# Attention with V stationary and P moving in two parts, in a changed order of the steps

## The chip, the cores and the metric

The kernel runs on one core of one Trainium2 chip. The metric is the device time of one launch in microseconds, the median of the runs.

## What is computed

One decoder layer on x of 2 x 1024 tokens and 256 features, in float32. The attention that the change rewrites is the first of three parts:

```python
# x = x + attn(layernorm(x));  16 heads of 64, S = 1024
q = einsum('bse,hed->bhsd', x, Wq) + bq          # k and v alike
scores = einsum('bhsd,bhtd->bhst', q, k) / sqrt(64)
scores = where(tril, scores, -inf)
out = einsum('bhst,bhtd->bhsd', softmax(scores), v)
return out.transpose(0, 2, 1, 3).reshape(B, S, 1024) @ Wo + bo
...
# x = x + cross_attention(context of 154 rows, layernorm(x), mask)
# y = layernorm(x);  x = x + gelu(y @ W1 + b1) @ W2 + b2 + top-2 of 8 experts of the same form
```

## The kernel before

**Phases.** Tokens are 16 tiles of 128 (NT), 8 (TB) in each of two batches. A prologue loads and normalizes x and keeps its transpose as xT_hi and xT_lo: a high part rounded to the type float32r (fp32r in rows of the profile) and the rest, also float32r, so that a product of f32 accuracy is made of three or two cheaper ones. Then come attention, cross-attention and feed-forward.

**A turn** of attention is one pair of heads (p, 8 of them) in one batch (b): 16 turns, two to a pass of a hardware loop, the last two written out. The list of attention() sets their order for every engine, and every engine has its own turn(), with semaphores between them. A turn has 16 steps s: row tile i = s // 2 (128 queries), head h = s % 2, so the scores of step s have (i + 1) x 128 columns. chunks says into which bank of PSUM the transposes of P go: up to four blocks of 128 in tp[0] or tp[1] by turns (s below 8), then four in tp[0] and the rest in tp[1].

TensorE in step s: waits for the exponentials of s (exp_done); transposes P (L1243); makes the scores of s + 2 (L1228, with the causal mask added at L1231); makes a slot of the next turn's projections where SLOT_OF has one for s (project, L1213; slot kinds are q, k and v halves of 512 tokens, and "turn", which transposes V's half back to token rows, L1198); and multiplies P and V of the same step (L1260): the block of P^T stationary, the 64 columns of V moving, in full f32. The product stands in acc[0] with queries on the partitions.

VectorE: copies tp[0] to probT (L708), takes the row maxima of s + 2 (L697), makes the high parts of the new q and k (high_parts, L682 and L687), and scales the product with 1 / sum into o_turn (L721). ScalarE: copies tp[1] to probT (L1043), makes the exponentials of s + 2 with their row sums (L1034), and takes projections out of acc[1] into fresh with their bias (L1028). GpSimd: the low parts of q (L556) and k (L563), and the stores of o_turn by row tiles into attention_out (L579). fresh has two buffers.

**Cross-attention** goes through tiles of 128 tokens in a software pipeline. A cycle has four quarters q, in which parts of the tile in work, of the last, of the next (near) and of the one after it (ahead) are interleaved. For the tile ahead, SyncE loads o_tile from attention_out, TensorE transposes its eight blocks in quarter 2 (L1337 and L1344), VectorE and ScalarE copy them into oT, and quarter 3 multiplies with Wo (L1355). In each quarter there are scores (L1290), products of the cross-attention (L1380 and L1384, with a sum of P's transposes through L1373), and transposes (L1364).

**Feed-forward.** The shared part and then blocks of 256 tokens for the experts: L1403 and L1417 are its multiplies, with float32r parts. The biases of all experts are loaded once (L455).

**Memory.** arena and arena_r (float32r) are two arrays of SBUF from which region() and region_r() cut buffers, which different phases use in turn.

## Time and profile before

| | |
|---|---|
| median of 3 runs | 1503.69 us (1502.04 to 1506.66) |
| the profiled execution | 1508.3 us, span 1506.5 us |
| mean granted clock of TensorE | 0.976 |
| TensorE busy | 1393.7 us, 93%, 10254 multiplies |
| weight loads of TensorE | 1263.2 us, 84% |
| VectorE busy | 1092.2 us, 72% |
| ScalarE busy | 710.0 us, 47% |
| GpSimd busy | 428.4 us, 28% |

The span is the time from the first to the last record in one profiled execution; the launch has some 2 us more. Attention lies between 57 and 792 us of the span, cross-attention up to 1113, feed-forward behind it. Busy times of overlapping multiplies are merged, so that the start of one piece to the start of the next is the surer measure of its cost. A wait is put down to the engine whose semaphore came last. The granted clock is given as a share of full speed: 1.00 stands for 2.4 GHz and 0.50 for 1.2 GHz.

### The profile page before, as it was taken

To read this page: it belongs to the slowest core of one execution; us is meant where nothing else is said; L and a number is where in the kernel's file an instruction comes from. 1 tells how busy PE (TensorE), PEld (TensorE's weight loads), DVE (VectorE), ACT (ScalarE), POOL (GpSimd) and SP (SyncE) were. 2 spreads that over 40 slices of the span, in tenths; PEclk is the share of its full clock that TensorE was granted. 3 is DMA by queue.
4 is the path that set the end of the run, shared out by engine and by line. 5 is a ranking of instruction groups with operands and counts; after the bars stand their busy time and mean duration, and the time that the engine had idled before them with its cause. 6 is when DMAs were issued, how large, how long until landed. Compare 5 with 4: busy or idle time off the path is not lost.

```text
span 1506.5 us, 31505 instructions
## 1 busy us (share of the span) xinstructions
PE 1393.7 (93%) x10254; PEld 1263.2 (84%) x10254; DVE 1092.2 (72%) x2535; ACT 710.0 (47%) x1557; POOL 428.4 (28%) x473
## 2 busy tenths in 40 slices
PE   4799999999999999999997999999959999999997
PEld 2588888888888888888886888888849999999997
DVE  5766776667766676666765878888665688888888
ACT  2344544444444454444443444444333566666652
POOL 3643553435543354433410001000117000000025
PEclk9999999999999999999998999999859999999999
DMA  7200000000000000000011111110052576666754
GB/s 224 74 24 12 12 23 10 23 10 10 23 10 23 10 18 16 10 12 11 13 43 47 45 39 40 40 39 25 12 185 98 178 227 222 214 218 213 222 164 141
DMA packets 88216, 112.32 MB, mean 75 GB/s; under 512 B 21459, under 2 KB 74983, under 8 KB 88039
## 3 DMA queue, kind: packets, MB, share of 16 engines
q1 hardware_dynamic: 80230, 92.81, 19.9%
q0 software_dynamic: 7936, 18.89, 4.0%
q8 instruction: 28, 0.46, 0.1%
q14 instruction: 22, 0.17, 0.0%
HBM read 82.83 MB, written 28.84 MB: 74 GB/s over the span
## 4 chain that ended last, share of the span: by engine, by line
PE 70%; DVE 17%; issue 6%; ACT 2%; POOL 2%; DMA 1%; SPq 0%; DVEq 0%; ACTq 0%
PE acc L1260 16%; PE acc L1417 10%; PE sc L1403 10%; PE sc L1228 7%; PE tp L1243 6%; PE acc L1213 6%; PE acc L1355 4%; DVE arena_r L687 3%; DVE arena L708 2%; PE acc L1384 2%; POOL x_sorted L615 2%; PE sc L1290 1%; PE tp L1364 1%; DVE arena L697 1%; DVE arena L772 1%
## 5 line engine op out<-in xcount | busy, mean ns | idle before, releaser
L1034 ACT ACTIVATE arena<-sc,arena 128x128 f32<-128x128 f32 (+7 forms) x256 | 189.7, 741 | 324.1 <-DVE arena L697 323.9
L1260 PEld LDWEIGHTS acc<-arena 128*128 128x128 f32 x2304 | 283.0, 191 | 57.0 <-DVE arena L708 26.4
L1260 PE MATMUL acc<-arena 128*128 128x64 f32 x2304 | 297.2, 274 | 32.5 <-DVE arena L708 16.2
L697 DVE TENSOR_REDUCE arena<-sc 128x1 f32<-128x128 f32 (+7 forms) x256 | 193.3, 755 | 59.6 <-PE sc L1231 59.3
L1228 PE MATMUL sc<-arena_r 128*128 128x512 f32 (+3 forms) x768 | 200.4, 369 | 0.0
L1417 PE MATMUL acc<-arena_r 128*128 128x256 f32 x1488 | 189.4, 288 | 5.3 <-DVE arena_r L919 5.3
L721 DVE TENSOR_SCALAR arena<-acc,arena 128x64 f32<-128x64 f32 x256 | 72.7, 284 | 163.5 <-PE acc L1260 159.6
L1417 PEld LDWEIGHTS acc<-arena_r 128*128 128x128 f32 x1488 | 184.4, 196 | 5.5 <-issue 5.5
L563 POOL TENSOR_TENSOR arena_r<-arena,arena_r 64x512 fp32r<-64x512 f32 x128 | 163.2, 1275 | 62.9 <-DVE arena_r L687 57.3
L1128 ACT ACTIVATE arena<-sc,b1T 128x256 f32<-128x256 f32 x248 | 104.1, 471 | 155.9 <-PE sc L1403 142.5
L1243 PE MATMUL tp<-ident,arena 128*128 128x128 f32 x1152 | 169.4, 274 | 1.3 <-ACT arena L1034 1.3
L579 POOL DMA_DIRECT2D attention_out<-arena x128 | 70.3, 549 | 291.1 <-DVE arena L721 283.4
L1243 PEld LDWEIGHTS tp<-ident,arena 128*128 128x128 f32 x1152 | 136.9, 153 | 1.5 <-issue 1.5
L1403 PE MATMUL sc<-arena_r 128*128 128x256 f32 x1104 | 136.2, 283 | 0.0
L1228 PEld LDWEIGHTS sc<-arena_r 128*128 128x128 f32 x768 | 125.8, 191 | 10.8
L1403 PEld LDWEIGHTS sc<-arena_r 128*128 128x128 f32 x1104 | 134.1, 192 | 0.0
L708 DVE COPY arena<-tp 128x512 f32<-128x512 f32 (+1 forms) x192 | 119.1, 620 | 9.3 <-PE tp L1243 0.9
L1213 PE MATMUL acc<-xT_hi,arena_r 128*128 128x512 f32 x384 | 115.9, 424 | 3.5 <-ACT arena L1028 2.1
L622 POOL DMA_INDIRECT arena<-y_sorted,dest x32 | 31.8, 994 | 299.7 <-DMA y_sorted<-arena 290.3
L1043 ACT ACTIVATE arena<-tp 128x128 f32<-128x128 f32 (+1 forms) x192 | 83.4, 434 | 60.6 <-PE tp L1243 59.3
L556 POOL TENSOR_TENSOR arena_r<-arena,arena_r 64x512 fp32r<-64x512 f32 x64 | 82.3, 1286 | 66.7 <-DVE arena_r L682 64.8
L919 DVE TENSOR_TENSOR arena_r<-arena,arena_r 128x512 fp32r<-128x512 f32 x124 | 86.5, 697 | 4.3
(194 smaller groups left out, 2316.6 us busy)
## 6 DMA issues: line engine op xcount, KB each, us to landing
arena<-in_L_ffn_exp_w_dram SPq DMA_DIRECT2D x23, 1024.0 KB, 5.5
arena<-in_L_ffn_exp_w_dram SPq DMA_DIRECT2D x46, 512.0 KB, 3.8
attention_out<-arena POOLq DMA_DIRECT2D x128, 64.0 KB, 1.9
arena<-attention_out SPq DMA_DIRECT2D x16, 512.0 KB, 3.7
x_sorted<-zero_rows SPq DMA_DIRECT2D x46, 128.0 KB, 2.3
arena<-x_sorted SPq DMA_DIRECT2D x23, 256.0 KB, 3.7
y_sorted<-arena SPq DMA_DIRECT2D x23, 256.0 KB, 5.4
x_sb<-in_x_dram SPq DMA_DIRECT2D x4, 512.0 KB, 6.2
```

The costliest lines, as they stand in the source:

```text
L563: i = pool.tensor_tensor(k_lo[b][h][rows, at], fresh[k % 2][own, :], k_hi[b][h][own, at].bitcast(F32), ALU.subtract)
L697: v.tensor_reduce(neg_max[:, s % 2:s % 2 + 1], sc[:, (s % 2) * 1024:(s % 2) * 1024 + n], AX.X, ALU.max, negate=True).then_inc(max_done, 1)
L708: v.tensor_copy(probT[s % 2][:, t0:t0 + m, :].rearrange("p a b -> p (a b)"), tp[0][:, 0:m * P]).then_inc(turned_taken[0], 1)
L919: v.tensor_tensor(h_lo[:, at, :], h_raw[k % 2], h_hi[:, at, :].bitcast(F32), ALU.subtract).then_inc(h_ready, 1)
L1034: act.activation(prob[s % 2][:, 0:n], sc[:, (s % 2) * 1024:(s % 2) * 1024 + n], ACT.Exp, bias=neg_max[:, s % 2:s % 2 + 1], accum_out=row_s ...
L1128: y = act.activation(h_raw[k % 2][:, i, :], sc[:, k * 512 + i * BLK:k * 512 + (i + 1) * BLK], ACT.Gelu, bias=b1T[:, ds(first_bias + 2 * k ...
L1213: mm = pe.matmul(acc[1][:], w[:, kind, c, :], x[:, c, tokens], start=(i == 0), stop=(i == len(terms) - 1))
L1228: pe.matmul(sc[:, at + n0:at + n0 + w], q_parts[b][h][:, i * P:(i + 1) * P], k[b][h][:, n0:n0 + w], start=(r == 0), stop=(r == 1 and not l ...
L1243: tr = pe.transpose(tp[k][:, r * P:(r + 1) * P], prob[h][:, (t0 + r) * P:(t0 + r + 1) * P], ident[:])
L1260: mm = pe.matmul(acc[0][:, 0:DH], probT[h][:, r, :], v_pair[b][:, r, h * DH:(h + 1) * DH], start=(r == 0), stop=(r == i))
L1403: mm = pe.matmul(sc[:, k * BLK:(k + 1) * BLK], w[:, c, at], x(c), start=(i == 0), stop=(i == len(terms) - 1))
L1417: mm = pe.matmul(acc[tt][:, 0:D], h[:, k, rows], w[:, k, :], start=(k == 0 and i == 0), stop=(k == FJ - 1 and i == 2))
```

## The change

**Products of P and V.** weigh_values replaces L1260. A unit n is a pair of row tiles (256 queries) and one head: 8 units in a turn, one after the even and one after the odd step of the pair. Blocks of V are stationary (128 columns wide: the high part of one head beside its low part, v_parts, made by VectorE in value_parts), and P^T moves, its high part (probT_hi, cast by ScalarE) and its low part (probT_lo, subtracted by VectorE), in 256 columns of queries, or 128 for the last block. All are float32r. The product stands in acc[0] with the head's 64 rows twice, from V's high and low part; ScalarE copies the second (lower_output) and VectorE adds the first (take_output) into o_turn, which now has features on the partitions and tokens in the columns.

**Order.** In a step TensorE now makes the scores of s + 2 first, then a unit, then the transposes, then the slot of projections. Units stand at steps 4, 5, 8, 9, 12 and 13, two steps behind the last transposes that they need; the last two of a turn stand at steps 0 and 1 of the next. VectorE takes the maximum before the low parts. The slots stand at even steps, and the weights' parts at step 13 (SPLIT_AT) in place of 12. The first turn is written out and the loop runs over turns 1 to 12.

**Sums.** 1 / sum is one reciprocal a turn (L721 is gone). At step 2 of the next turn TensorE transposes it, ScalarE copies it, and SyncE writes it to row_inverses in HBM and reads it back spread over all partitions (inv_b). GpSimd multiplies the whole o_turn with it at step 8 (scale_turn), and SyncE stores o_turn in one transfer of 512 KB, where GpSimd had issued eight.

**Parts of q and k.** GpSimd makes the high parts as well as the low ones (parts); high_parts on VectorE is gone.

**Cross-attention and behind it.** attention_out lies transposed, so SyncE loads oT directly; the eight transposes and two copies for a tile go. o_turn and inv_b lie in x_sb, so x is loaded again; w_pair and fresh lie in wo_sb, which is loaded when attention's projections are over. The experts' biases b2_all also lie in wo_sb and are loaded behind the first expert's weights. x3_rows and y_got lie in context and wo_sb. arena has 7238 words in place of 12288, arena_r 26112 in place of 13824.

```diff
+        w_pair = wo_flat[:, 0:3 * C * P].rearrange("p (k c e) -> p k c e", k=3, c=C)
+        fresh = [wo_flat[:, 3 * C * P + i * S // 2:3 * C * P + (i + 1) * S // 2] for i in range(2)]
+        x_halves = [x_sb[:, i * TB // 2:(i + 1) * TB // 2, :].rearrange("p a d -> p (a d)") for i in range(4)]
+        o_turn, inv_b = x_halves[0::2], x_halves[1::2]
...
+        probT_hi, probT_lo = [[region_r(TB, 2 * P) for _ in range(2)] for _ in range(2)]
+        v_parts = [region_r(TB, 2 * P) for _ in range(2)]
...
-        SPLIT_AT = 12
+        SLOT_OF = {2 * i: i for i in range(8)}
+        SPLIT_AT = 13
+        SCALE_AT = 8
+        PV_UNITS = TB
+        UNIT_OF = {s: i for i, s in enumerate((4, 5, 8, 9, 12, 13))}
+        UNIT_BEHIND = {0: PV_UNITS - 2, 1: PV_UNITS - 1}
...
+            with loop(0, NP - 2) as p:
+                turn(p, 1, True, True, True)
+                turn(p + 1, 0, True, True, True)
...
+            def spread_inverses(t, b):
+                sp.wait_ge(inv_rows_ready, t + 1)
+                sp.dma_start(inv_dram[b], inv_rows[b][0:2 * TB, :]).then_inc(inv_stored, 16)
+                sp.wait_ge(inv_stored, t * 16 + 16)
+                sp.wait_ge(o_scaled, t - 1 + FREE_2)
+                for h in range(2):
+                    sp.dma_start(inv_b[b][half_rows[h], :].rearrange("d (i s) -> d i s", s=P),
+                                 inv_dram[b].rearrange("(i h) s -> h i s", h=2)[h].partition_broadcast(DH)
+                                 ).then_inc(inv_in, 16)
...
+                sp.dma_start(oT[u], o_dram.rearrange("r d t -> d r t")[:, :, ds(t * P, P)]).then_inc(o_staged[u], 16)
...
+            sp.dma_start(b2_all[:], eb2.rearrange("e d -> (e d)").partition_broadcast(P)
+                         .rearrange("p (e d) -> p e d", d=D)).then_inc(b2_in, 16)
...
-                    if not isinstance(t, int) or t * QK + k > 0:
...
+                for h in range(2):
+                    i = pool.tensor_copy(hi[h][own[h], at], new[own[h], :])
+                if what == "k":
+                    i.then_inc(k_hi_own, 1)
...
-                                               q_parts[b][h][own, at].bitcast(F32), ALU.subtract)
-                    i.then_inc(lo_ready, 1)
+                        i = pool.tensor_copy(hi[h][other[h], at], new[own[h], :])
...
                     for h in range(2):
-                        own = half_rows[h]
-                        for rows in half_rows:
...
+                    pool.wait_ge(k_lo_own, nth)
+                for h in range(2):
...
+            def scale_turn(t, b):
+                pool.wait_ge(inv_in, t * 32 + 32)
+                pool.wait_ge(o_taken, t * PV_UNITS + PV_UNITS + FREE)
+                pool.tensor_tensor(o_turn[b], o_turn[b], inv_b[b], ALU.mult).then_inc(o_scaled, 1)
...
+                at = v_parts[b][:, half * 4:half * 4 + 4, :].rearrange("p j (g d) -> p j g d", d=DH)
+                step(v.tensor_copy(at[:, :, 0::3, :], new))
+                v.tensor_tensor(at[:, :, 1:3, :], new, at[:, :, 0::3, :].bitcast(F32), ALU.subtract).then_inc(v_taken, 1)
...
+            def low_probabilities(it, s):
+                i, h = s // 2, s % 2
+                for k, t0, m in chunks[s]:
+                    v.wait_ge(hi_taken[k], it * FILLS + fills[s][k])
+                    at = slice(i % 2 * P, (i % 2 + 1) * P)
+                    v.tensor_tensor(probT_lo[h][:, t0:t0 + m, at], tp[k][:, 0:m * P].rearrange("p (a b) -> p a b", b=P),
+                                    probT_hi[h][:, t0:t0 + m, at].bitcast(F32), ALU.subtract).then_inc(turned_taken[k], 1)
+            def take_output(it, b, n):
+                own, _ = unit_rows(n)
+                v.wait_ge(o_low_done, it * PV_UNITS + n + 1)
+                if n == 0:
+                    v.wait_ge(o_stored, it * 16 - 16 + 16 * FREE_2)
+                v.tensor_tensor(o_turn[b][own, n // 2 * 2 * P:(n // 2 + 1) * 2 * P], acc[0][own, 0:2 * P], o_low[own, :],
+                                ALU.add).then_inc(o_taken, 1)
...
-                    step(v.reciprocal(row_inv[:, s:s + 1], row_sum[:, s:s + 1]))
-                    v.wait_ge(pv_done, it * STEPS + s + 1)
-                    if s == 0:
-                        v.wait_ge(o_free, it + FREE_2 - 1)
-                    v.tensor_scalar(o_turn[b][:, s // 2, (s % 2) * DH:(s % 2 + 1) * DH],
-                                    acc[0][:, 0:DH], row_inv[:, s:s + 1], None, ALU.mult).then_inc(o_taken, 1)
+                    low_probabilities(it, s)
+                    if behind and s in UNIT_BEHIND:
+                        take_output(it - 1, 1 - b, UNIT_BEHIND[s])
+                    if s in UNIT_OF:
+                        take_output(it, b, UNIT_OF[s])
+                    if next_turn and s in SLOT_OF:
+                        value_parts(it + 1, 1 - b, SLOT_OF[s])
...
+            def high_probabilities(it, s):
+                i, h = s // 2, s % 2
+                for k, t0, m in chunks[s]:
+                    act.wait_ge(turned[k], it * FILLS + fills[s][k])
+                    act.activation(probT_hi[h][:, t0:t0 + m, i % 2 * P:(i % 2 + 1) * P],
+                                   tp[k][:, 0:m * P].rearrange("p (a b) -> p a b", b=P), ACT.Copy).then_inc(hi_taken[k], 1)
+            def lower_output(it, n):
+                own, other = unit_rows(n)
+                act.wait_ge(pv_done, it * PV_UNITS + n + 1)
+                act.activation(o_low[own, :], acc[0][other, 0:2 * P], ACT.Copy).then_inc(o_low_done, 1)
...
+                    if behind and s in UNIT_BEHIND:
+                        lower_output(it - 1, UNIT_BEHIND[s])
+                    if s in UNIT_OF:
+                        lower_output(it, UNIT_OF[s])
+                    high_probabilities(it, s)
                     if s + 2 < STEPS:
-                        softmax(it, s + 2)
...
+            def weigh_values(it, b, n):
+                pair_of, h = n // 2, n % 2
+                if n == 0:
+                    pe.wait_ge(v_taken, it * HALVES + HALVES)
+                    after(pe, inv_rows_ready, it)
+                pe.wait_ge(o_taken, it * PV_UNITS + n + FREE)
+                for k in range(2):
+                    pe.wait_ge(turned_taken[k], it * FILLS + fills[4 * pair_of + 2 + h][k] + FREE)
+                last = 2 * pair_of + 1
+                for r in range(last + 1):
+                    cols = slice(0 if r < last else P, 2 * P)
+                    for part in (probT_hi, probT_lo):
+                        mm = pe.matmul(acc[0][:, cols], v_parts[b][:, r, h * P:(h + 1) * P], part[h][:, r, cols],
+                                       start=(r == 0 and part is probT_hi), stop=(r == last and part is probT_lo))
+                mm.then_inc(pv_done, 1)
+            def turn_inverses(it, b):
+                pe.wait_ge(inv_ready, it + 1)
+                pe.wait_ge(o_taken, it * PV_UNITS + PV_UNITS + FREE)
+                pe.transpose(acc[0][0:2 * TB, 2 * P:3 * P], row_inv[b], ident[:]).then_inc(inv_turned, 1)
...
-                    i, h = s // 2, s % 2
+                    h = s % 2
                     pe.wait_ge(exp_done, it * STEPS + s + 1)
+                    if s + 2 < STEPS:
+                        scores(it, b, s + 2)
+                    elif next_turn:
+                        scores(it + 1, 1 - b, s + 2 - STEPS)
+                    if behind and s in UNIT_BEHIND:
+                        weigh_values(it - 1, 1 - b, UNIT_BEHIND[s])
+                    if s in UNIT_OF:
+                        weigh_values(it, b, UNIT_OF[s])
...
+                    if behind and s == INVERT_AT:
+                        turn_inverses(it - 1, 1 - b)
...
-                    if s == 0:
...
-                    for k, t0, m in chunks[s]:
-                        pe.wait_ge(turned_taken[k], it * FILLS + fills[s][k] + FREE)
-                        for r in range(t0, t0 + m):
-                            mm = pe.matmul(acc[0][:, 0:DH], probT[h][:, r, :], v_pair[b][:, r, h * DH:(h + 1) * DH],
-                                           start=(r == 0), stop=(r == i))
-                    mm.then_inc(pv_done, 1)
...
                         for r in range(J):
-                            mm = pe.matmul(acc[1][:, 0:D], oT[:, r, :], wo_sb[:, r, :], start=(r == 0), stop=(r == J - 1))
+                            mm = pe.matmul(acc[1][:, 0:D], oT[ahead.odd][:, r, :], wo_sb[:, r, :], start=(r == 0), stop=(r == J - 1))
                         mm.then_inc(y_done, 1)
```

**TensorE, steps 13 and 14 of a turn**, before: the transposes of step 13, the scores of step 15, a slot, the products of step 13, and the transposes of step 14 with the first scores of the next turn behind them. Bank tp[0] takes the first four transposes of a step, tp[1] the others. "x" counts multiplies as the program issues them (an f32 one of L1260 has two records in the profile); ISA and REGISTER_ALU are waits and register work.

```order
L1243 MATMUL tp<-ident,arena 128x128 x7
L1228 MATMUL sc<-arena_r 128x512 x4
L1231 MATMUL sc<-causal,identb 128x128
L1196 REGISTER_ALU
L1198 MATMUL acc<-ident,arena 128x128 x4
L1258 REGISTER_ALU
L1260 MATMUL acc<-arena 128x64 x7
L1238 REGISTER_ALU
L1243 MATMUL tp<-ident,arena 128x128 x8
L1222 ISA
L1228 MATMUL sc<-arena_r 128x128 x2
L1231 MATMUL sc<-causal,identb 128x128
```

After, from the end of the unit of step 13:

```order
L1340 MATMUL acc<-arena_r 128x256 x10
L1340 MATMUL acc<-arena_r 128x128 x2
L1365 REGISTER_ALU
L1367 MATMUL tp<-ident,arena 128x128 x7
L1354 REGISTER_ALU
L1315 ISA
L1321 MATMUL sc<-arena_r 128x128 x2
L1324 MATMUL sc<-causal,identb 128x128
L1365 REGISTER_ALU
L1367 MATMUL tp<-ident,arena 128x128 x8
L1289 REGISTER_ALU
L1291 MATMUL acc<-ident,wo_sb 128x128 x4
```

Between the transposes of steps 13 and 14 stood a slot and products; now only three short multiplies stand there, and the slot has moved behind the transposes of step 14.

**GpSimd, one k slot of the next turn**, before: four subtractions of 64 partitions and 512 columns, and the store of a row tile.

```order
L552 REGISTER_ALU
L563 TENSOR_TENSOR arena_r<-arena,arena_r 64x512 x4
L578 REGISTER_ALU
L579 ISA
L579 DMA attention_out<-arena 128x128
```

After:

```order
L606 REGISTER_ALU
L611 CAST arena_r<-wo_sb 64x512 x2
L614 ISA
L617 CAST arena_r<-wo_sb 64x512 x2
L619 REGISTER_ALU
L622 TENSOR_TENSOR arena_r<-wo_sb,arena_r 64x512 x2
L626 TENSOR_TENSOR arena_r<-wo_sb,arena_r 64x512 x2
```

Four casts from fresh (in wo_sb) stand ahead of the four subtractions, and the store is gone from the queue.

**TensorE, quarter 2 of a tile of cross-attention**, before:

```order
L1290 MATMUL sc<-arena_r 128x308 x2
L1293 MATMUL sc<-arena,identb 128x308
L1373 MATMUL acc<-ident,arena 128x128
L1337 MATMUL tp<-ident,arena 128x128 x4
L1344 MATMUL acc<-ident,arena 128x128 x4
L1380 MATMUL acc<-v_rest,arena 128x68
L1384 MATMUL acc<-v_main,arena 128x17 x4
```

After:

```order
L1406 MATMUL sc<-arena_r 128x308 x2
L1409 MATMUL sc<-arena,identb 128x308
L1477 MATMUL acc<-ident,arena 128x128
L1484 MATMUL acc<-context,arena 128x68
L1488 MATMUL acc<-context,arena 128x17 x4
```

The eight transposes that stood between L1373 and the products are gone.

## Rows read from the trace of the kernel before

**Rows 1.** Windows: stretch, length; PE, PEld, DVE, ACT, POOL busy; PEclk, DMA, GB/s.

```profile
57.00:792.00 735.00, 702.48 (x5129) 618.87 (x5128) 499.18 (x1181) 344.35 (x797) 308.47 (x314) 1.00 0.06 16
792.00:1113.00 321.00, 289.01 (x1963) 252.55 (x1962) 241.35 (x696) 133.23 (x300) 27.91 (x51) 0.94 0.13 40
...
200.00:400.00 200.00, 191.69 (x1383) 167.97 (x1383) 136.62 (x328) 94.11 (x218) 91.34 (x91) 1.00 0.05 15
```

**Rows 2.** One line's instructions: VectorE's copies of the biases, one a turn.

```profile
L703 DVE COPY bias_now<-bias_qkv x14: 157/163/171, 103.7 to 708.3; 128x3 f32 x13, 128x3 f32<-128x3 f32 x1
```

**Rows 3.** TensorE's timeline late in a turn: start, busy us, engine, line, tile, count.

```profile
366.02 1.18 PE L1213 MATMUL acc<-xT_hi,arena_r 128*128 128x512 f32 x4
...
367.50 1.45 PE L1260 MATMUL acc<-arena 128*128 128x64 f32 x12
368.79 0.93 PE L1243 MATMUL tp<-ident,arena 128*128 128x128 f32 x7
369.48 1.17 PE L1228 MATMUL sc<-arena_r 128*128 128x512 f32 x4
...
370.56 1.73 PE L1260 MATMUL acc<-arena 128*128 128x64 f32 x14
372.12 0.93 PE L1243 MATMUL tp<-ident,arena 128*128 128x128 f32 x7
```

**Rows 4.** TensorE's timeline in feed-forward.

```profile
1178.33 5.92 PE L1403 MATMUL sc<-arena_r 128*128 128x256 f32 x48
1184.09 0.60 PE L1425 MATMUL tp<-ident,arena 128*128 128x128 f32 x4
```

**Rows 5.** Page, part 5: group xcount, busy, mean ns, idle before and releaser.

```profile
L1034 ACT ACTIVATE arena<-sc,arena 128x128 f32<-128x128 f32 (+7 forms) x256 | 189.7, 741 | 324.1 <-DVE arena L697 323.9
...
L1260 PE MATMUL acc<-arena 128*128 128x64 f32 x2304 | 297.2, 274 | 32.5 <-DVE arena L708 16.2
L697 DVE TENSOR_REDUCE arena<-sc 128x1 f32<-128x128 f32 (+7 forms) x256 | 193.3, 755 | 59.6 <-PE sc L1231 59.3
```

**Rows 6.** Groups by form: ScalarE's copy and VectorE's subtraction of 512 columns.

```profile
L1043 ACT ACTIVATE arena<-tp 128x512 f32<-128x512 f32 x48 | 28.6, 597 | 41.2 <-PE tp L1243 41.2
...
L927 DVE TENSOR_TENSOR arena_r<-tp,arena_r 128x512 fp32r<-128x512 f32 x23 | 15.7, 685 | 5.5 <-ACT arena_r L1137 5.5
```

**Rows 7.** Groups by form on GpSimd, whole span.

```profile
L563 POOL TENSOR_TENSOR arena_r<-arena,arena_r 64x512 fp32r<-64x512 f32 x128 | 163.2, 1275 | 62.9 <-DVE arena_r L687 57.3
...
L511 POOL TENSOR_SCALAR_AFFINE_SELECT lower<-ones 128x128 f32<-128x128 f32 x1 | 0.3, 292 | 0.1
...
L514 POOL TENSOR_SCALAR_AFFINE_SELECT head_of<-ones 128x8 f32<-128x8 f32 x1 | 0.2, 192 | 0.1
```

**Rows 8.** TensorE's timeline in cross-attention, two tiles; brackets: idle before, releaser.

```profile
1055.58 0.44 PE L1380 MATMUL acc<-v_rest,arena 128*128 128x68 f32 x2 [0.18 <-DVE arena L792]
...
1071.86 0.27 PE L1373 MATMUL acc<-ident,arena 128*128 128x128 f32 x1
1073.25 0.44 PE L1380 MATMUL acc<-v_rest,arena 128*128 128x68 f32 x2 [1.12 <-DVE arena L792]
...
1074.78 0.53 PE L1290 MATMUL sc<-arena_r 128*128 128x308 f32 x2
...
1075.19 0.78 PE L1290 MATMUL sc<-arena_r 128*128 128x308 f32 x2
```

**Rows 9.** A window of 8 us in cross-attention, columns as in rows 1.

```profile
1075.00:1083.00 8.00, 8.00 (x42) 6.96 (x40) 3.97 (x11) 3.60 (x9) 0.58 (x1) 0.57 0.05 16
```

**Rows 10.** GpSimd's timeline in the prologue, first and last low parts.

```profile
33.42 2.77 POOL L556 TENSOR_TENSOR arena_r<-arena,arena_r 64x512 fp32r<-64x512 f32 x2 [9.99 <-DVE arena_r L682]
...
47.29 5.40 POOL L563 TENSOR_TENSOR arena_r<-arena,arena_r 64x512 fp32r<-64x512 f32 x4 [0.43 <-DVE arena_r L687]
```

**Rows 11.** TensorE's timeline in the prologue, the first scores.

```profile
54.38 0.59 PE L1228 MATMUL sc<-arena_r 128*128 128x128 f32 x2
```

**Rows 12.** SyncE's timeline: the biases of the experts.

```profile
1108.54 5.71 SPq L455 DMA_DIRECT2D arena<-in_L_ffn_exp_b_dram  x1
```

More of the change, by code:

```diff
@@ L219, in decoder_layer @@
         yb = region(TT, D)
-        b2_all = region(NE, D)
-        x3_rows = region(NT, D)
-        place[0] -= NT * D
-        y_got = [region(RING, D) for _ in range(2)]
+        y_got = [context[:, 0:RING * D].rearrange("p (t d) -> p t d", d=D), wo_sb[:]]
+        x3_rows = y_got
+        b2_all = wo_sb
         place_r[0] = 0
@@ L736, in counted_loop @@
                 with v.Fori(first, end) as p:
-                    step.loop(p, NB * STEPS)
+                    step.loop(p, NB * HALVES)
                     yield p
```

318 lines of the change are left out of this document (157 added, 161 removed).

## The prediction, made before the changed kernel had run

> **What bounds the kernel now.** I read the stages first [rows 1]. Attention fills 735 of the 1506.5 us, and TensorE is busy in 702.5 of them at the full clock; cross-attention takes 321 us, with TensorE busy in 289; feed-forward has the rest. The change rewrites attention, so its turn is the unit to price. The copy of the biases opens turns 1 to 14, from 103.7 to 708.3 us [rows 2]: 13 turns in 604.6 us, **46.5 us each**. Between 200 and 400 us TensorE idles 8.3 us in 4.3 turns, 1.9 us a turn [rows 1], and VectorE, ScalarE and GpSimd are busy 68, 47 and 46%. So a turn is TensorE's work plus 1.9 us of waits, and I read that work piece by piece, each from its start to the next piece's start [rows 3]: in a late step 12 to 14 multiplies of P and V, each 0.108 to 0.111 us; 7 transposes in 0.69 us, 0.099 each; the scores of 1024 columns in 1.08 us; a projection in 1.48 us.
>
> **Products of P and V.** A turn has 36 tiles of P for each of two heads, and each f32 multiply is two instructions: 144 in a turn (2304 over 16 turns [rows 5]). At 0.111 us: 16.0 us. The new form has P^T, split in a high and a low part, moving with 256 columns behind 128 stationary ones: 2 parts x 2 heads x (2 + 4 + 6 + 8) = 80 instructions, 16 of them with 128 columns. The nearest rows are the feed-forward multiplies of the same type and 256 columns, each with its own weights: 48 in 5.76 us, 0.120 us each [rows 4]. 80 x 0.120 = 9.6 us. Gain: 16.0 - 9.6 = **6.4 us a turn**. Bounds from other sizes: at the 0.099 of a transpose's 128 columns 8.1 us would be saved, at the 0.247 of a projection's 512 columns 3.8 lost. I take 6.4, since rows 4 have the very shape. One transpose of the inverses is added, 0.1 us.
>
> **Waits of TensorE.** Before, the multiplies stood in the step of their own transposes and waited for the copy of P^T. Now they are two steps late, so this wait (nearly all of the 1.9 us) goes. What is late next is the transpose bank: transposes of a step may start only when ScalarE has copied the bank's high part and VectorE has then formed the low part. That is a loop: 0.60 us of ScalarE and 0.69 us of VectorE for 512 columns [rows 6], and about 0.5 us around them (the record of the last transpose ends 0.24 us after the next piece's start [rows 3], the rest is an estimate for three hand-overs): **1.8 us**. Small steps alternate banks and are safe. From step 8 on both banks are used in every step, and what TensorE has between two uses decides: from step 9 to 10 the scores (1.06 us, so 0.7 is missing); 10 to 11 0.1 missing; 11 to 12 0.3, since VectorE also makes V's parts there; 12 to 13 a projection and a unit, nothing missing; 13 to 14 only next turn's scores of 128 columns (0.7 us, 1.1 missing); 14 to 15 0.55 missing. Sum 2.75 us. The turn is 46.5 - 6.4 - 1.9 + 2.75 + 0.1 = 41.05, and 41.2 with the boundaries of the units.
>
> Is another engine then the bound? ScalarE: exponentials 189.7 us over 16 turns, 11.9; all 24 copies of P^T, half of them of 512 columns, some 10; projections and outputs 6: 28 us of 41. VectorE: maxima 193.3 us over 16, 12.1 [rows 5]; low parts 11; outputs and V's parts 5: 28 us. Both are covered on average; where they are late is the 2.75 above. GpSimd now does the high parts too. A subtraction of 64x512 takes 1.28 us [rows 7]. No copy of that size is in the trace. Its one-input operations grow from 192 ns at 8 columns to 292 at 128 [rows 7], 0.83 ns a column, which makes 0.61 us at 512; the bound above is the subtraction's 1.28 us. At 0.61 a q slot is 2 x 0.61 + 2 x 1.31 + 0.3 = 4.1 us and a k slot 8.2 us, with the scaling (2.3) and the weights (0.9 a turn) 28 us. The queue runs: q0 from 4.6 us after the turn's start to 8.8, q1 9.4 to 13.6, k0 to 21.8, k1 to 30.0, scaling to 32.3. ScalarE reaches the first V projection at 21.8 us, just when k0 frees its buffer; so the cover is there, but nothing is left over. SyncE gets the stores and the loads of the inverses, with 20 us to spare for each.
>
> **The clock.** Steps 13 to 15 become 5.5 us of transposes, waits and tiny score multiplies, with no product of P and V between. When cross-attention had such a stretch the clock fell: TensorE waited 1.12 us at 1072.1, and the same multiplies took 0.78 instead of 0.55 us from 1075.19 on [rows 8]; from 1075 to 1083 the granted clock was 0.57 of full speed, some 7 us at 1.2 instead of 2.4 GHz [rows 9]. Price in a turn: between 0 (in the 735 us of attention the clock never fell) and 3.4 us (7 us at 1.2 GHz in place of 2.4). I take 1.0. The turn is **42.2 us**, 4.3 less than now. The Trainium skill (TensorE: Matmul & The Clock Gate, Part 4) says that transposes do not count as busy time for the clock. By that rule the clock falls in nearly every turn, which is rival (b). The trace leans against it: in earlier tiles transposes filled the gap of 1072.1, and the clock held [rows 8].
>
> **Outside the turns.** Fifteen turns: 15 x 4.3 = 64 us less. The last turn (37.8 us, 754.8 to 792.6) has no projections to hide the bank loop; its multiplies save 6.4, the loop costs about 6.5, the clock 2, and the last two units, 3.8 us, now follow it: **+5 us**. Prologue: GpSimd forms low parts from 33.42 to 52.69 and TensorE starts scores at 54.38 [rows 10, 11]; with high parts in the same queue it needs 2 x 4.1 + 2 x 8.2 = 24.6 us from 32.5: **+5 us**. Start of cross-attention: eight transposes and their copies before the first output product go: **-3 us**. Its steady tiles: per tile 8 transposes (0.87 us of TensorE) go, but they filled a wait. After them TensorE still waited 0.18 us for VectorE's copy, at 1055.58; in a tile that has none it waited 1.12 us for the same copy, to 1073.25 [rows 8]. So **nothing** is gained there, and the longer waits cost some clock: +2. Experts: the 1 MB of biases, issued in 5.71 us [rows 12], is now loaded behind the first expert's weights, where VectorE waits for it: +1.5 (0 to 5). Sum: -64 + 5 + 5 - 3 + 2 + 1.5 = **-54 us**. The profiled execution took 1508.3 us (span 1506.5), 4.6 above the median 1503.7. 1508.3 - 54 = 1454; on the median's scale **1450 us**.
>
> **Rivals.** (a) The bank loop is overlapped better and the clock never falls: the waits are 1.5 us a turn, the turn 39.9, 15 x 6.6 = 99 us less, +9 around: 1414. For it: full clock throughout attention. Against: VectorE and ScalarE are in order and the loop has both.
> (b) The clock falls once in each turn for 7 us, and in a third of the cross tiles: turn 44.6, 28 us less, last turn +7, tiles +8, others +3: 1494. For it: rows 8 and 9. Against: dense scores and projections stand close on either side.
> (c) Slower: GpSimd's copies cost what its subtractions cost, 1.28 us. Then k0 ends at 26.2 us, ScalarE stands 4.4 us at the first V projection with the exponentials behind it, and TensorE behind these: turn 46.6; the prologue grows by 8 more, the last turn and the rest as above: 1504 + 20 = 1524. It costs from anything above 0.61 on, since k0 has no room, and crosses to slower at about 1.1 us a copy. Against: the slope of the one-input rows [rows 7].
> (d) The chain of ScalarE and VectorE is longer than walked, by 3 us a turn: 1495.
>
> **Numbers.** Forecast 0.58, with its own range 1425 to 1475; (a) 0.15, (b) 0.14, (c) 0.07, (d) 0.06. The range 1410 to 1495 leaves out (c) and the tails. A measurement can tell 0.3% (4.5 us) from no change: faster 0.90, same 0.03, slower 0.07.
>
> **What the next profile would show.** The distance of two bias copies: 42 us. The products of P and V: 1280 instructions at 0.12 us. TensorE waiting for VectorE's low part in steps 9, 13 and 14, 2.7 us a turn. GpSimd casts of 64x512 at 0.61 us. The granted clock within attention a little under 1. Cross-attention unchanged in length within 5 us, with a 1.1 us wait a tile. Wrong would be: a turn of over 45 us, ScalarE waiting for GpSimd, or a shorter cross-attention tile.

## The result, and the profile after it

| | before | after |
|---|---|---|
| median | 1504.3 us | 1449.0 us (1444.5 to 1450.2, 4 runs) |
| ratio, 95% interval | | 0.9624 (0.9607 to 0.9642) |
| profiled execution, span | 1508.3, 1506.5 us | 1448.7, 1447.1 us |

The change takes 55 us off the median, and the forecast was 1450. The two spans differ by 59.4 us, since the profiled execution of before was 4 us above its median. By stage, with the forecast beside it, from landmarks of TensorE:

| stretch | before | after | difference | forecast |
|---|---|---|---|---|
| start to first scores | 54.4 | 58.0 | +3.6 | +5 |
| 15 turns | 700.4 | 622.4 | -78.0 | -64 |
| last turn, to the first product with Wo | 40.4 | 44.0 | +3.6 | +2 |
| cross-attention, to the first multiply of feed-forward | 318.4 | 330.1 | +11.7 | +2 |
| feed-forward | 392.9 | 392.6 | -0.3 | +1.5 |

The last turn begins one turn behind the last copy of the biases (639.1 + 41.3 = 680.4 us); cross-attention runs from 724.4 us to the first multiply of feed-forward at 1054.5, before from 795.2 to 1113.6. So the good total holds two misses of opposite sign, +9.7 us in cross-attention and -14 in the turns. Windows of the profile after, columns as in rows 1:

```profile
60.50:639.10 578.60, 535.09 (x3641) 460.18 (x3642) 416.09 (x755) 423.60 (x1002) 361.79 (x356) 0.99 0.10 28
...
724.40:1054.50 330.10, 283.53 (x1830) 245.26 (x1829) 231.75 (x680) 124.12 (x286) 29.94 (x51) 0.90 0.15 46
...
200.00:400.00 200.00, 184.79 (x1269) 159.07 (x1268) 144.53 (x264) 146.10 (x346) 123.88 (x122) 1.00 0.10 30
```

VectorE's copies of the biases, one a turn as in rows 2:

```profile
L784 DVE COPY bias_now<-bias_qkv x15: 101/104/157, 60.5 to 639.1; 128x3 f32 x12, 128x3 f32<-128x3 f32 x3
```

Fourteen turns in 578.6 us are **41.3 us a turn** (46.5 before, forecast 42.2). TensorE is busy in 535.1 of them, 38.2 a turn, and idle 3.1. The granted clock is 1.00 from 200 to 400 us, and what is below it in the first window is the end of a fall that began in the prologue. Between 200 and 400 us GpSimd's busy time has gone from 91 to 124 us and ScalarE's from 94 to 146 [rows 1]. The page's groups:

```profile
L762 DVE TENSOR_TENSOR arena_r<-tp,arena_r 128x512 fp32r<-128x512 f32 (+3 forms) x384 | 202.0, 553 | 131.7 <-ACT arena_r L1116 125.7
...
L1367 PE MATMUL tp<-ident,arena 128*128 128x128 f32 x1152 | 179.4, 282 | 38.3 <-DVE arena_r L762 38.3
...
L1340 PE MATMUL acc<-arena_r 128*128 128x256 f32 (+1 forms) x1280 | 176.5, 285 | 4.8 <-DVE x_sb L771 4.8
...
L611 POOL CAST arena_r<-wo_sb 64x512 fp32r<-64x512 f32 x128 | 77.9, 608 | 173.7 <-ACT wo_sb L1102 160.5
```

1280 instructions replace 2304 [rows 5]; the wait has moved from the products to the transposes (38.3 us, for VectorE's low part), and the cast that no row of before showed takes 608 ns. TensorE's timeline, one turn:

```profile
640.90 2.09 PE L1340 MATMUL acc<-arena_r 128*128 128x256 f32 x16
642.83 0.30 PE L1367 MATMUL tp<-ident,arena 128*128 128x128 f32 x1
...
644.63 0.27 PE L1348 MATMUL acc<-ident,arena 128*16 128x128 f32 x1 [0.86 <-DVE x_sb L771]
...
662.11 0.88 PE L1367 MATMUL tp<-ident,arena 128*128 128x128 f32 x6 [0.52 <-DVE arena_r L762]
...
664.61 0.88 PE L1367 MATMUL tp<-ident,arena 128*128 128x128 f32 x6 [0.31 <-DVE arena_r L762]
...
674.53 1.12 PE L1367 MATMUL tp<-ident,arena 128*128 128x128 f32 x8 [0.84 <-DVE arena_r L762]
...
676.61 1.25 PE L1367 MATMUL tp<-ident,arena 128*128 128x128 f32 x8 [0.27 <-DVE arena_r L762]
```

Sixteen multiplies of a unit in 1.93 us are 0.121 each. The transposes of steps 10, 11, 14 and 15 wait, as the loop of the banks has it. The wait at 644.63 was in no sum: the transpose of the inverses shares the bank acc[0] with the last unit, which VectorE has not taken yet. Three of the waits between 105 and 640 us (engine, tile and line; the releaser; us in total, times, longest):

```profile
PE tp L1367 <- DVE arena_r L762: 29.8, 52, 0.9
...
ACT wo_sb L1102 <- POOL arena_r L626: 14.0, 13, 1.1
...
PE acc L1348 <- DVE x_sb L771: 10.1, 13, 0.9
```

**The start of cross-attention.** TensorE's and GpSimd's timelines:

```profile
724.44 3.69 PE L1459 MATMUL acc<-wo_sb,arena 128*128 128x256 f32 x16
735.13 0.69 PE L1416 MATMUL tp<-ident,arena 128*128 128x128 f32 x2 [7.00 <-DVE arena L880]
```

```profile
730.94 2.34 POOL L635 TENSOR_TENSOR x_sb<-x_sb 128x1024 f32<-128x1024 f32 x1 [35.17 <-DMA x_sb<-row_inverses]
...
734.14 0.55 POOL L669 TENSOR_TENSOR arena<-arena,power 128x1 f32<-128x1 f32 x1 [0.18 <-POOL arena L657]
```

The power of tile 0's normalization stands behind the scaling of the last turn, which waits for the inverses from HBM. Before, the same place looked so:

```profile
795.23 5.38 PE L1355 MATMUL acc<-wo_sb,arena 128*128 128x256 f32 x16 [0.94 <-DVE arena L823]
803.88 0.44 PE L1300 MATMUL tp<-ident,arena 128*128 128x128 f32 x2 [3.26 <-DVE arena L803]
```

The wait was 3.26 us, but behind a product of 5.38 us in place of 3.69. From the start of the product to the transposes it was 8.65 us and is now 10.69, so the start is 2.0 us longer, and not the 3.7 by which the waits differ. From the first product with Wo to the second it has gone from 15.3 to 16.5 us, 1.2 of the 11.7 us.

**Two later tiles**, TensorE's timeline:

```profile
850.09 0.44 PE L1484 MATMUL acc<-context,arena 128*128 128x68 f32 x2 [1.05 <-DVE arena L869]
...
853.48 4.68 PE L1459 MATMUL acc<-wo_sb,arena 128*128 128x256 f32 x16
...
869.39 0.44 PE L1484 MATMUL acc<-context,arena 128*128 128x68 f32 x2 [1.12 <-DVE arena L869]
...
872.18 3.62 PE L1459 MATMUL acc<-wo_sb,arena 128*128 128x256 f32 x16
```

Each tile now has a wait of 1.0 to 1.1 us there. Before, it stood at 816.62 and at 1073.25 [rows 8], in tiles without transposes in that quarter. Between 740 and 999 us there are 14 such waits, and behind six of them the clock falls to its lower level: the product with Wo takes 4.68 us in place of 3.62. From the second to the last product with Wo, 14 tiles, the period is 18.45 us, where it was 17.71: another 10.4 of the 11.7 us. The time at the lower level in cross-attention has gone from 42 to 66 us.

### The profile page after: what moved, and what is told of

The parts are those of the page before. It is cut to its first block, busy times and chain, and to the rows that moved or that the text cites. A ratio compares the mean times of both kernels' runs of the same rounds, so it can differ in the third digit from the quotient of the medians.

```text
span 1447.1 us, 28634 instructions
## 1 busy us (share of the span) xinstructions
PE 1292.6 (89%) x9118; PEld 1158.7 (80%) x9118; DVE 1047.4 (72%) x2183; ACT 835.1 (58%) x1877; POOL 517.9 (36%) x553
## 4 chain that ended last, share of the span: by engine, by line
PE 55%; POOL 15%; DVE 14%; issue 7%; ACT 6%; DMA 1%; SPq 0%; DVEq 0%; ACTq 0%; POOLq 0%
PE acc L1521 11%; PE sc L1507 11%; PE acc L1340 8%; POOL arena_r L626 6%; PE acc L1306 5%; PE tp L1367 4%; PE acc L1459 4%; POOL arena_r L622 3%; PE sc L1321 3%; ACT arena_r L1116 3%; DVE arena_r L762 3%; PE acc L1488 2%; POOL x_sorted L680 2%; POOL arena_r L611 2%; PE sc L1406 2%
## 5 line engine op out<-in xcount | busy, mean ns | idle before, releaser
L762 DVE TENSOR_TENSOR arena_r<-tp,arena_r 128x512 fp32r<-128x512 f32 (+3 forms) x384 | 202.0, 553 | 131.7 <-ACT arena_r L1116 125.7
L1367 PE MATMUL tp<-ident,arena 128*128 128x128 f32 x1152 | 179.4, 282 | 38.3 <-DVE arena_r L762 38.3
L1116 ACT ACTIVATE arena_r<-tp 128x512 fp32r<-128x512 f32 (+3 forms) x384 | 176.3, 490 | 29.9 <-PE tp L1367 24.8
L1521 PEld LDWEIGHTS acc<-arena_r 128*128 128x128 f32 x1488 | 184.5, 196 | 5.5 <-issue 5.5
L1340 PE MATMUL acc<-arena_r 128*128 128x256 f32 (+1 forms) x1280 | 176.5, 285 | 4.8 <-DVE x_sb L771 4.8
L626 POOL TENSOR_TENSOR arena_r<-wo_sb,arena_r 64x512 fp32r<-64x512 f32 x128 | 164.3, 1283 | 8.8
L1340 PEld LDWEIGHTS acc<-arena_r 128*128 128x128 f32 x1280 | 162.6, 192 | 5.5 <-DVE x_sb L771 5.5
L611 POOL CAST arena_r<-wo_sb 64x512 fp32r<-64x512 f32 x128 | 77.9, 608 | 173.7 <-ACT wo_sb L1102 160.5
L687 POOL DMA_INDIRECT context<-y_sorted,dest x16 | 16.2, 1012 | 295.5 <-DMA y_sorted<-arena 291.0
L1165 ACT ACTIVATE arena<-route 128x512 f32<-128x512 f32 x64 | 40.5, 632 | 113.2 <-DVE route L851 113.2
L1102 ACT ACTIVATE wo_sb<-acc,bias_now 128x512 f32<-128x512 f32 x96 | 66.0, 688 | 54.6 <-POOL arena_r L626 32.1
L1123 ACT ACTIVATE arena<-acc 64x256 f32<-64x256 f32 x128 | 48.4, 378 | 77.2 <-PE acc L1340 76.1
```

The lines of the kernel that those rows point to most:

```text
L611: i = pool.tensor_copy(hi[h][own[h], at], new[own[h], :])
L626: i = pool.tensor_tensor(lo[h][other[h], at], new[own[h], :], hi[h][own[h], at].bitcast(F32), ALU.subtract)
L762: v.tensor_tensor(probT_lo[h][:, t0:t0 + m, at], tp[k][:, 0:m * P].rearrange("p (a b) -> p a b", b=P), probT_hi[h][:, t0:t0 + m, at].bitca ...
L1116: act.activation(probT_hi[h][:, t0:t0 + m, i % 2 * P:(i % 2 + 1) * P], tp[k][:, 0:m * P].rearrange("p (a b) -> p a b", b=P), ACT.Copy).the ...
L1340: mm = pe.matmul(acc[0][:, cols], v_parts[b][:, r, h * P:(h + 1) * P], part[h][:, r, cols], start=(r == 0 and part is probT_hi), stop=(r = ...
L1367: tr = pe.transpose(tp[k][:, r * P:(r + 1) * P], prob[h][:, (t0 + r) * P:(t0 + r + 1) * P], ident[:])
```

## The experiments

Each is one edit of the changed kernel, or in 10 to 12 several together, against runs of the kernel before on the same chip (their medians lie between 1504.3 and 1505.6 us).

**1. Two projections one step later.**

```diff
-        SLOT_OF = {2 * i: i for i in range(8)}
+        SLOT_OF = {0: 0, 2: 1, 4: 2, 6: 3, 9: 4, 10: 5, 13: 6, 14: 7}
```

> The two V projections of the next turn move from steps 8 and 12 to steps 9 and 13, everything else as in the changed kernel (1449.0 us, turn 41.3 us). Theory A, the loop of the transpose banks is what TensorE waits for late in a turn: the waits ahead of the transposes of steps 10 and 14 (0.52 and 0.84 us in the turn at 640 us) are filled by a projection, and steps 9 and 13 still have scores and a unit between their transposes; the turn falls by 1.2 to 1.4 us, fifteen turns by 18 to 21 us: about 1430 us. Theory B, GpSimd or the chain of ScalarE and VectorE sets the length of a turn, and TensorE's waits only show its spare time: they come back at other steps, 1445 to 1450 us.

Measured: 1452.7 us, ratio 0.9647 (0.9631 to 0.9663), 41.7 us a turn. Its waits of TensorE, 105 to 640 us:

```profile
PE acc L1340 <- DVE x_sb L771: 27.9, 26, 1.1
...
PE tp L1367 <- DVE arena_r L762: 8.1, 12, 1.0
```

Of the wait at the transposes 21.7 us went, as theory A had it, but 27.9 us of another came: units 3 and 5 (steps 9 and 13) now stand 1.5 us behind the unit before them, with no projection between, and wait for VectorE to take the one before out of acc[0]. So the kernel is not faster. A projection covers one of two loops, by where it stands: the one of the transpose banks or the one of acc[0]. (Giving units the two halves of the bank by turns was not tried: the Trainium skill, PSUM — Partial Sum Buffer, Terms, has TensorE's write and another engine's read of one bank and quadrant at the same time as a collision. No run here shows it.)

**2. The transpose of the inverses one step later.**

```diff
-        INVERT_AT = 2
+        INVERT_AT = 3
```

> The transpose of the inverses moves from step 2 to step 3 (INVERT_AT), everything else as in the changed kernel. It now stops TensorE for 0.86 us in every turn, until VectorE has taken the unit of step 1. Theory A: one step later this is done, and the wait goes: 15 x 0.85 = 13 us less, about 1436 us. Theory B: the bank acc[0] is shared, so the unit of step 4 then waits for ScalarE's copy of the inverses for as long: 1446 to 1450 us.

Measured: 1451.4 us, ratio 0.9647 (0.9629 to 0.9665). Theory B holds. The wait at L1348 is gone, and this one has come, once a turn:

```profile
PE acc L1340 <- ACT arena L1128: 13.7, 12, 1.2
```

**3 and 4. Something in cross-attention's wait.** The fourth has seven multiplies of 256 columns in place of the eight transposes.

```diff
+                elif q == 2 and ahead.real:
+                    if near.real:
+                        pe.wait_ge(xn2_low, near.t + 1)
+                    for r in range(4):
+                        pe.transpose(tp[1][:, r * P:(r + 1) * P], ident[:], ident[:])
+                    for r in range(4):
+                        pe.transpose(tp[1][:, r * P:(r + 1) * P], ident[:], ident[:])
```

> Eight transposes of a constant, whose results nobody reads, are put back into quarter 2 of the cross-attention tiles, where the old kernel had its transposes of the attention output. Cross-attention grew by 11.7 us with the change (first product with Wo to first multiply of feed-forward: 318.4 before, 330.1 after) while its work shrank. Theory A, the clock: the transposes had filled a wait of TensorE, and without them the clock falls more often (65.8 us at half clock in cross-attention against 41.8 before). Then the stretch shrinks by some 10 us with them: 1439 us, and the time at half clock falls to about 42. Theory B, something else made the tile longer (the transposed loads, the order on SyncE): the transposes only cost, between 0 and 14 x 0.87 us: 1449 to 1461 us.

> As the run before, but with seven plain multiplies of 256 columns (0.84 us by the 0.120 of the attention units) in place of the eight transposes, results read by nobody. If the clock is the cause and any work of TensorE holds it, both runs come out alike, near 1439 us. If only multiplies hold it and transposes do not, this one is at 1439 and the run with transposes at 1449 or more. If the clock is not the cause, both are at 1449 to 1461 us.

Measured: 1439.0 us with transposes, ratio 0.9556 (0.9539 to 0.9573), and 1437.3 us with multiplies, 0.9558 (0.9536 to 0.9580). Adding idle work made the kernel 10 to 12 us faster. A tile with transposes:

```profile
862.80 0.60 PE L1452 MATMUL tp<-ident 128*128 128x128 f32 x4
863.24 0.60 PE L1454 MATMUL tp<-ident 128*128 128x128 f32 x4
864.09 0.44 PE L1491 MATMUL acc<-context,arena 128*128 128x68 f32 x2 [0.25 <-DVE arena L869]
```

Windows over all but the last tiles, of the changed kernel, of the third experiment and of the fourth:

```profile
725.00:999.00 274.00, 242.41 (x1598) 209.79 (x1597) 199.34 (x581) 106.02 (x245) 25.59 (x44) 0.94 0.15 45
```

```profile
726.00:990.50 264.50, 244.57 (x1722) 214.85 (x1721) 199.47 (x581) 105.84 (x245) 25.77 (x44) 0.98 0.16 47
```

```profile
725.00:991.00 266.00, 245.78 (x1707) 216.04 (x1706) 199.46 (x581) 105.77 (x245) 25.45 (x43) 0.97 0.16 46
```

The stretch from the first product with Wo to feed-forward is 318.5 us with the transposes, as before the change, and the period of a tile 17.64; the time at the lower level in it falls from 66 to 38 us. Theory A holds, and the two fillings act alike. The profiled execution of the fourth took 1443.5 us, 6 above its median, and has one fall of the clock more than the third's, at 750 us, which is the 0.97 against 0.98. The Trainium skill (TensorE: Matmul & The Clock Gate, Part 4) says of a transpose that it doesn't count as TensorE being busy in the same way. Here the granted clock is 0.98 with transposes in the wait and 0.97 with multiplies in it, so for this gap the trace does not show that difference.

**5. The last scaling behind the first power.**

```diff
             attention(turn, pool.Fori)
-            scale_turn(TURNS - 1, 1)
...
                     pool.tensor_tensor(ln2_r, ln2_var, power[:, 0:1], ALU.pow).then_inc(rstd2_done, 1)
+                    if ahead.j is None and ahead.n == 0:
+                        scale_turn(TURNS - 1, 1)
```

> Only the scaling of the very last turn moves in GpSimd's program: behind its first power of cross-attention (tile 0) instead of ahead of it. In the changed kernel it waits there for the inverses to come back from HBM (35.2 us idle, then 2.34 us of work, 730.94 to 733.3), the power of tile 0 stands behind it and starts at 734.14, VectorE waits 3.65 us for it, and TensorE 7.00 us to 735.13; in the kernel before TensorE waited 3.26 us there. Theory: the place in GpSimd's queue costs 3.3 to 3.7 us, and one or two falls of the clock behind it; without it 1443 to 1446 us. Rival: the loads of x and of the outputs, which stand behind the scaled output on SyncE, then come later and stop the tiles instead: 1448 to 1450 us.

Measured: 1444.5 us, ratio 0.9599 (0.9586 to 0.9613). The interval overlaps a little with the changed kernel's (0.9607 to 0.9642), so that a gain of some 4 us is likely and its size uncertain. TensorE and GpSimd, in the fastest of its executions:

```profile
733.56 0.69 PE L1417 MATMUL tp<-ident,arena 128*128 128x128 f32 x2 [5.92 <-DVE arena L881]
```

```profile
730.50 0.55 POOL L668 TENSOR_TENSOR arena<-arena,power 128x1 f32<-128x1 f32 x1 [6.34 <-DVE arena L842]
731.02 2.34 POOL L635 TENSOR_TENSOR x_sb<-x_sb 128x1024 f32<-128x1024 f32 x1
```

The median is in the forecast range, but the wait itself shrinks by only 1.1 us, to 5.92: the power now waits 6.34 us for VectorE's chain of the residual. The rest comes behind the second product with Wo, where the period of a tile is 18.18 us in place of 18.45, 3.8 us in 14 tiles, with less time at the lower level of the clock (48 us in cross-attention in place of 66).

**6. More casts on GpSimd.**

```diff
+                if what == "k":
+                    for h in range(2):
+                        pool.tensor_copy(lo[h][own[h], at], new[own[h], :])
+                    for h in range(2):
+                        pool.tensor_copy(lo[h][other[h], at], new[own[h], :])
```

> GpSimd makes four casts more of 64x512 in each of the two k slots (0.61 us each, into buffers that are overwritten), as if a cast cost twice as much: 4.9 us more a turn. It tests how much room its queue has, which the prediction put at none. Theory A, no room: ScalarE waits 2.4 us longer at the first V projection and about as much at the second, TensorE behind it: the turn grows by 2.4 to 4.9 us, the whole by 36 to 73 us: 1485 to 1522. Theory B, a part of the wait is absorbed by the two steps of distance: 1455 to 1480 us.

Measured: 1508.3 us, ratio 1.0019 (1.0005 to 1.0033), 45.0 us a turn. ScalarE's wait, and what it does to TensorE 2.5 us later, from two timelines, and a window:

```profile
586.63 0.69 ACT L1107 ACTIVATE wo_sb<-acc,bias_now 128x512 f32<-128x512 f32 x1 [3.69 <-POOL arena_r L631]
```

```profile
589.12 1.12 PE L1372 MATMUL tp<-ident,arena 128*128 128x128 f32 x6 [3.21 <-DVE arena_r L767]
```

```profile
200.00:400.00 200.00, 177.62 (x1172) 153.27 (x1171) 131.97 (x244) 134.71 (x322) 135.24 (x150) 0.96 0.10 28
```

Theory A holds: 4.9 us of work more make the turn 3.7 longer, and the whole gain of the change is gone. Eight casts more on twelve are as much work as casts of 1.02 us, though all of it stands in the k slots. ScalarE's wait is 2.6 us longer than the 1.1 of the changed kernel. With a wait of 3.2 us in it every turn now has a fall of the clock, about 3.5 us long (7 in two of eleven turns), where the changed kernel, whose TensorE waits 0.9 us at most in these turns, has none. By an estimate, 3.5 us at half the clock cost 1.7 us, so nearly half of the 3.7 us is the clock and not the queue.

**7. A short low part.** From the second turn on it leaves out seven eighths of the low part of P.

```diff
+                    w = P if isinstance(it, int) and it == 0 else 16
+                    some = slice(i % 2 * P, i % 2 * P + w)
```

> From the second turn on VectorE subtracts only 16 of every 128 columns of the low part of P (the rest is left from the first turn), so an operation of 512 columns in the loop of the transpose banks falls from 0.69 to a fraction of it; TensorE's work is unchanged. What it leaves out is the low part itself, only the time is of interest. Theory A, the loop of the banks is a bound by itself: TensorE's 2.2 us a turn behind the low part (29.8 us between 105 and 640 us) go, 15 x 2.2 = 33 us less: 1416 us. Theory B, another chain (the single bank of the products, ScalarE) takes over at once: 1435 to 1449 us.

Measured: 1419.1 us, ratio 0.9425 (0.9411 to 0.9440), 39.7 us a turn. Theory A holds, three us short of its number, of which part is luck: the fifteen turns give 24 us, not 33, and the last turn and cross-attention the other 6. VectorE's operation behind each bank is the bound of the late steps. Between 105 and 640 us a wait for it of 12.3 us is left, where it was 29.8:

```profile
PE tp L1369 <- DVE arena_r L764: 12.3, 30, 0.9
```

**8. Units one step late.**

```diff
-        UNIT_OF = {s: i for i, s in enumerate((4, 5, 8, 9, 12, 13))}
+        UNIT_OF = {s: i for i, s in enumerate((3, 4, 7, 8, 11, 12))}
```

> The first six units of a turn stand one step behind the transposes that they need (steps 3, 4, 7, 8, 11 and 12) instead of two; nothing else is changed. Between the transposes and the unit lie then only the scores of one step, 0.7 to 1.2 us, where ScalarE's copy and VectorE's low part need 1.8 us by the prediction. Theory A, the distance of two steps is what removed the wait of the products: each of six units waits 0.5 to 1 us, 3 to 6 us a turn: 1490 to 1535 us. Theory B, the transposes' own wait for the same engines shrinks by as much: 1449 to 1465 us.

Measured: 1496.6 us, ratio 0.9934 (0.9916 to 0.9953), 44.4 us a turn. The size is theory A's. The waits seem to tell of another cause:

```profile
PE acc L1340 <- DVE x_sb L771: 34.7, 36, 1.0
...
PE acc L1340 <- DVE arena_r L762: 3.5, 12, 0.3
```

Over 12 turns the units wait 3.5 us for their P^T and 34.7 for the bank of the products: moved by one step, three pairs of units lost the projection between them. But a wait is put down to what came last, and here the two come close together. In the second unit of a pair:

```profile
624.74 1.02 DVE L762 TENSOR_TENSOR arena_r<-tp,arena_r 128x512 fp32r<-128x512 f32 x2 [0.56 <-ACT arena_r L1116]
625.68 0.40 DVE L771 TENSOR_TENSOR x_sb<-acc,arena 64x256 f32<-64x256 f32 x1
```

```profile
626.32 1.61 PE L1340 MATMUL acc<-arena_r 128*128 128x256 f32 x12 [1.04 <-DVE x_sb L771]
```

VectorE's L762 is the low part that this unit needs, done at 625.76, and the taking of the unit before it is done at 626.08. With the bank free the unit would still wait some 0.7 us for its own P^T. By an estimate from this turn, the distance of one step costs about 2 of the 3.1 us a turn by itself, as theory A has it, and the shared bank the rest. The run does not separate the two.

**9 and 10. The bank set free earlier**, alone and with the slots of experiment 1:

```diff
-                    low_probabilities(it, s)
                     if behind and s in UNIT_BEHIND:
                         take_output(it - 1, 1 - b, UNIT_BEHIND[s])
                     if s in UNIT_OF:
                         take_output(it, b, UNIT_OF[s])
+                    low_probabilities(it, s)
```

> VectorE takes a unit's output (take_output) ahead of the low parts of the same step instead of behind them; nothing else is changed. In the changed kernel the bank of the products comes free only when VectorE has waited for the transposes of the step and for ScalarE, which is why the transpose of the inverses stops TensorE 0.86 us a turn. Theory A, the place in VectorE's order: that wait goes and no other comes, 15 x 0.8 = 12 us and up to 3 more at the end of attention: about 1436 us. Theory B, VectorE now waits there for ScalarE's copy of the lower half, the low parts come later by 0.4 us or more, and the transposes of steps 10 to 15 wait longer: 1445 to 1456 us.

> As the run before, and the two V projections at steps 9 and 13 as in the first experiment, where the transposes' wait fell from 29.8 to 8.1 us (between 105 and 640 us) and 27.9 us of waits of the units for VectorE's taking of the unit before came in its place. Theory A, one shared bank of products is what gave that gain back: with the early taking both waits go, the turn is 41.75 - 2.15 - 0.8 = 38.8 us, fifteen turns of 2.5 us less than in the changed kernel: 1412 us. Theory B, the sum of ScalarE's and VectorE's chains, or GpSimd's queue, is the floor: 1430 us or more.

Measured: 1426.8 us, ratio 0.9480 (0.9466 to 0.9494), 40.3 us a turn; and 1400.6 us, ratio 0.9296 (0.9282 to 0.9310), **38.6 us a turn**. Theory A holds in both. Waits of TensorE in the second, 105 to 600 us, its biases, and its window:

```profile
PE tp L1367 <- DVE arena_r L762: 8.4, 13, 1.0
...
PE acc L1348 <- DVE x_sb L771: 0.5, 3, 0.2
```

```profile
L784 DVE COPY bias_now<-bias_qkv x15: 101/104/154, 60.1 to 600.4; 128x3 f32 x12, 128x3 f32<-128x3 f32 x3
```

```profile
200.00:400.00 200.00, 196.25 (x1362) 170.05 (x1361) 153.82 (x282) 156.25 (x370) 136.39 (x132) 1.00 0.11 32
```

TensorE is busy in 196 of 200 us. The same slots that were worth nothing in experiment 1 are worth 26 us here, since the second loop is open: the gain of one needs the other. Both runs are some 10 us better than expected. The last turn, whose units have no projections between them, falls from 44.0 to 37.4 us in both, where the first expectation had up to 3 us for it and the second none; another 3 us come from the fifteen turns.

**11 and 12. Together**: 10, 5, and 3 or 4.

> All changes that gained time, together: the early taking and the slots at 9 and 13 (1400.6 us), the scaling of the last turn behind the first power (-4.5 us alone), and eight transposes in quarter 2 of cross-attention to hold the clock (-10.0 us alone). If the three lie in different places and add up: 1386 us. Rival: the scaling and the filling both act through the clock at the start of cross-attention, and overlap: 1389 to 1392 us.

> As the run before, with seven plain multiplies in place of the eight transposes (-11.7 us alone against -10.0, which the intervals do not tell apart). The same sum: 1385 us. If plain multiplies hold the clock where transposes do not, this one is faster by 3 us or more and shows less time at half clock between 680 and 980 us.

Measured: 1389.9 us, ratio 0.9248 (0.9226 to 0.9269), and 1389.7 us, ratio 0.9238 (0.9223 to 0.9253). The rival holds: experiments 3 and 5 overlap. From the first product with Wo to feed-forward the kernel with both takes 317.5 us, and with the transposes alone 318.5, so the late scaling adds 1 us to them. Multiplies and transposes are again alike. This is the fastest version found, 4% below the changed kernel.

## Why the prediction was right, and where not

The time and the main mechanism, fewer and cheaper multiplies of P and V with a loop of the transpose banks in their place, came out. Within 1 us of the total is luck: the turns gave 14 us more than forecast and cross-attention 10 less. The single terms tell more.

- **Products of P and V: right.** 0.120 us each was forecast from rows 4, 0.121 was measured. TensorE's work in a turn is 38.2 us; by the forecast's terms (46.5 - 1.9 - 6.4 + 0.1) 38.3.
- **Waits of TensorE: right in sum, one missed.** The loop of the banks costs 2.3 us a turn (29.8 over 13; forecast 2.75), ahead of the transposes of steps 10, 11, 14 and 15, as the sum has it; the 0.3 us for step 12 did not come, and the list of signs, which names steps 9, 13 and 14, does not fit its own sum. Experiment 7 shows it to be a bound. Missed was the transpose of the inverses, priced at 0.1 us and no wait: it stops TensorE 0.8 us. The forecast looked at the transpose banks and never at the bank acc[0], whose release VectorE's order puts behind its longest wait. Experiments 1, 2 and 9 show that.
- **The clock in a turn: wrong.** "I take 1.0" was 0; the clock falls in none of the fifteen turns (but once in the last, at 715 us). With the waits that is the difference between 42.2 and 41.3, and 14 us over fifteen turns. The lower bound was the trace's own row (full clock in 735 us of attention) and would have been the better value. Rival (b), a fall a turn, came in experiment 6, once a wait of 3.2 us stood in the turn.
- **GpSimd: right.** 0.61 us a cast, drawn through two one-input rows, was 0.608. The Trainium skill (GPSIMD Engine Reference, 4.1) puts its one-input operations about level with VectorE and two-input ones at half its speed; the trace agrees: for 512 columns GpSimd takes 0.61 us a cast and 1.28 a subtraction, VectorE, from PSUM, 0.68 (L747) and 0.69 [rows 6]. "Nothing is left over" is right too: ScalarE waits 1.1 us a turn, and experiment 6, with the work of 1.02 us a cast, brings the kernel back to the time before, where the prediction had about 1.1.
- **Cross-attention: the term that was mis-sized.** "Nothing is gained there, +2" was +11.7. The mechanism was named (the transposes filled a wait of 1.1 us, and the longer waits cost clock), and rows 8 showed its price in a tile that had no transposes. But the price was then taken for a few tiles, although every tile would be such a one. Experiment 3 gives 10 us back and the old length of the stretch.
- **The last turn: +3.6 against +2.** The second unit of each pair waits about 1 us for acc[0], since no projection stands between the two; with the bank set free earlier it is 6.6 us shorter (experiments 9 and 10). It is the same bank that the forecast did not look at.
- **The start of cross-attention** holds 1.2 of the 11.7 us. The place of the last scaling in GpSimd's queue was not looked at; experiment 5 gives some 4 us for it, with an interval that touches the changed kernel's.
- **Prologue and biases of the experts** came out at +3.6 and -0.3, where +5 and +1.5 were taken.

## What to carry to other kernels

Work that stands in another engine's wait is not free to remove: these transposes, replaced by a direct load, left the kernel 10 us slower than it is with idle work in their place, since the clock falls behind the open gap; look at what the trace shows in the few places that already lack such work, and price all the others by it. When a wait is taken away, list every bank and buffer that the same engine shares there and ask which instruction frees each, and what stands in front of that instruction: moving one call on VectorE ahead of a wait was worth 22 us, and 26 more with an order that had been worth nothing without it. A dependence that is filled by chance, like that between two units that a projection happens to cover, has to be found before anything is moved.

## What the runs showed of the hardware

- Transposes and plain multiplies, put into a wait of 1.1 us a tile, held the granted clock alike in cross-attention (0.98 and 0.97, against 0.94 with the gap left open).
- In the fifteen turns of attention the clock did not fall behind waits of up to 0.9 us, and in experiment 6 it fell in each turn behind one of 3.2 us; in cross-attention it fell behind six of fourteen waits of 1.0 to 1.1 us.
- A multiply of 256 columns with its own stationary block took 0.121 us in attention and 0.120 in feed-forward.
